# Graph layer on one core: an edge's source, place and weight binned as three packed bf16 patterns in place of five values

### What does this kernel compute?

```python
# x (6250, 256) f32; src, dst (200000,) i32, dst sorted; edge_weight (200000,) f32
xn = layernorm(x)
g  = segment_sum(edge_weight[:, None] * xn[dst], src, 6250)          # the edges
x  = x + g + linear_attention(xn)                                     # softmax over nodes, batch norm
x  = x + moe(layernorm(x))                                            # 8 experts, top 2, GELU
```

### What does the change do?

An edge now has three values of 16 bits, each held as a bf16 bit pattern. The first (`idb`) packs the source within its block (7 bits), the place in the window plus one (8 bits) and bit 30 of the weight's f32 pattern. The second is the upper half of the weight (`w1b`). The third is the lower half plus 128 with bit 14 of the upper half left out as the diff shows. `NV` goes from 5 to 3, so `R` and `bp` have 147 columns where they had 245. The values are taken apart again on VectorE in a new piece of the binning at step `UNPACK_AT`, and `dve_decode` only copies and converts. The preparation of the values, before round 0, has other operations on VectorE, one on GpSimd where there were two, and one on ScalarE where there were three.

```diff
-    NV = 5
+    NV = 3
+    ID, TOP, REST = range(3)
+    FARTHEST = 254
+    UNPACK_AT = LAST_AT + 3
-        self.values = (self.srcb, self.relb, self.w1b, self.w2b, self.w3b)
+        self.values = (self.idb, self.w1b, self.w2b)
...
-    def act_parts(self, act, n):
-        if n == 0:
-            act.wait_ge(self.e_in, 48)
-            self.nc.scalar.copy(self.w1b[:, :], self.ew).then_inc(self.w_cast, 1)
-        else:
-            act.wait_ge(self.w_left, n)
-            self.nc.scalar.copy((self.w2b, self.w3b)[n - 1][:, :], self.rest).then_inc(self.w_cast, 1)
+    def act_parts(self, act):
+        act.wait_ge(self.e_in, 48)
+        self.nc.scalar.copy(self.w1b[:, :], self.ew_top).then_inc(self.w_cast, 1)
     def pool_parts(self, pool):
-        nc.gpsimd.tensor_tensor(self.rest, self.ew, self.w1b[:, :], ALU.subtract).then_inc(self.w_left, 1)
-        pool.wait_ge(self.w_cast, 2)
-        pool.wait_ge(self.w_left, 1)
-        nc.gpsimd.tensor_tensor(self.rest, self.rest, self.w2b[:, :], ALU.subtract).then_inc(self.w_left, 1)
+        pool.wait_ge(self.w_cut, 1)
+        self.nc.gpsimd.tensor_scalar(self.w2b[:, :].bitcast(U16), self.rest, float(P), None, ALU.add)\
+            .then_inc(self.w_rest, 1)
... (dve_lists, last piece)
-        self.link(dve, nc.vector.tensor_single_scalar(self.src_i, self.src_i, P - 1, op=ALU.bitwise_and))
-        self.link(dve, nc.vector.tensor_copy(self.srcb[:, :], self.src_i))
+        nc.vector.tensor_single_scalar(self.rest, self.ew_bits, 0xBFFF, op=ALU.bitwise_and).then_inc(self.w_cut, 1)
+        nc.vector.tensor_single_scalar(self.src_i, self.src_i, P - 1, op=ALU.bitwise_and)
+        self.link(dve, nc.vector.tensor_scalar(self.bit14, self.ew_bits, 0x4000, 1, ALU.bitwise_and,
+                                               ALU.logical_shift_left))
+        nc.vector.tensor_tensor(self.idb[:, :].bitcast(U16), self.src_i, self.bit14, ALU.add)
... (dve_relate)
+        self.link(dve, nc.vector.tensor_scalar(self.dst_f, self.dst_f, float(self.FARTHEST), float(P), ALU.min,
+                                               ALU.mult))
+        ids = self.idb[:, :].bitcast(U16)
+        self.link(dve, nc.vector.tensor_tensor(ids, ids, self.dst_f, ALU.add))
... (dve_share)
-            for v in ((0, 1, 2), (3, 4))[late]:
+            for v in ((0, 1), (2,))[late]:
                 nc.vector.tensor_tensor(self.R[:, s % 2, 0:b - a, v, :, :], onehot[:, a:b, k, :, :],
                                         self.of_pairs(self.values[v], q, k, a, b), ALU.mult)
...
-            nc.vector.tensor_tensor(self.next_rows[:, :, :], self.raw[:, 0:GN, 1, :].rearrange("p k b -> p b k"),
-                                    lows.to_broadcast([P, NB, GN]), ALU.add).then_inc(self.rows_ready, 1)
+            near = self.dst_of[:, 0:GN, :]
+            self.next_link(dve, q, nc.vector.tensor_scalar(near, self.bits[self.ID][:, 0:GN, :], 23, 255,
+                                                           ALU.arith_shift_right, ALU.bitwise_and))
+            nc.vector.scalar_tensor_tensor(self.next_rows[:, :, :], near.rearrange("p k b -> p b k"), 1.0,
+                                           lows.to_broadcast([P, NB, GN]), ALU.max, ALU.add).then_inc(self.rows_ready, 1)
+        if n == self.UNPACK_AT:
+            dve.wait_ge(self.kept, (q + 1) * CB)
+            ids, top, rest = self.bits
+            w, sign = self.weight_of[:, :, :], self.sign_of[:, :, :]
+            nc.vector.tensor_scalar(self.src_of[:, :, :], ids, 16, P - 1, ALU.arith_shift_right, ALU.bitwise_and)
+            nc.vector.tensor_scalar(self.dst_of[:, GN:CB, :], ids[:, GN:CB, :], 23, 255, ALU.arith_shift_right,
+                                    ALU.bitwise_and)
+            nc.vector.tensor_scalar(sign, ids, 17, 0x4000, ALU.arith_shift_right, ALU.bitwise_and)
+            self.next_link(dve, q, nc.vector.tensor_scalar(w, rest, 16, 0xFFFF, ALU.arith_shift_right, ALU.bitwise_and))
+            self.next_link(dve, q, nc.vector.tensor_scalar(w, w, -float(P), 0.0, ALU.add, ALU.max))
+            self.next_link(dve, q, nc.vector.tensor_tensor(w, w, sign, ALU.bitwise_or))
+            self.next_link(dve, q, nc.vector.tensor_tensor(w, w, top, ALU.bitwise_or))
     def dve_decode(self, dve, q):
-        dve.wait_ge(self.kept, (q + 1) * CB)
-        self.next_link(dve, q, nc.vector.tensor_tensor(self.part[:, :, :], raw[:, :, 2, :], raw[:, :, 3, :], ALU.add))
-        nc.vector.tensor_copy(self.recb[:, :, 0:CB], raw[:, :, 0, :].rearrange("p k b -> p b k"))
-        nc.vector.tensor_copy(self.recd[:, :, :], raw[:, GN:CB, 1, :].rearrange("p k b -> p b k"))
-        nc.vector.tensor_tensor(self.scale[:, :, :], self.part[:, :, :].rearrange("p k b -> p b k"),
-                                raw[:, :, 4, :].rearrange("p k b -> p b k"), ALU.add).then_inc(self.decoded, 1)
+        nc.vector.tensor_copy(self.recb[:, :, 0:CB], self.src_of[:, :, :].rearrange("p k b -> p b k"))
+        nc.vector.tensor_scalar_add(self.recd[:, :, :], self.dst_of[:, GN:CB, :].rearrange("p k b -> p b k"), -1.0)
+        nc.vector.tensor_copy(self.scale[:, :, :], self.weight_of[:, :, :].bitcast(F32).rearrange("p k b -> p b k"))\
+            .then_inc(self.decoded, 1)
```

More of the change, by code:

```diff
@@ L10 @@
 I32 = mybir.dt.int32
+U16 = mybir.dt.uint16
 U32 = mybir.dt.uint32
@@ L123 @@
     assert LAST_AT < NB
-    LINKS = 1 + LP + 2 + 2 + 1 + CB + 1
+    UNPACK_AT = LAST_AT + 3
+    assert UNPACK_AT < NB
+    LINKS = 1 + LP + 2 + 2 + 1 + CB + 1 + 4
     def __init__(self, nc, st, above, iota49, iota128, ident, low_i):
@@ L128, in __init__ @@
         NV, NE = self.NV, self.NE
-        self.srcb = st.sb("srcb", [P, ET], BF16)
         self.blk = st.sb("blk", [P, ET], BF16)
-        self.relb = st.sb("relb", [P, ET], BF16)
+        self.idb = st.sb("idb", [P, ET], BF16)
         self.w1b = st.sb("w1b", [P, ET], BF16)
         self.w2b = st.sb("w2b", [P, ET], BF16)
-        self.w3b = st.sb("w3b", [P, ET], BF16)
-        self.values = (self.srcb, self.relb, self.w1b, self.w2b, self.w3b)
+        self.values = (self.idb, self.w1b, self.w2b)
         self.cmin = st.sb("cmin", [P, NCH])
@@ L155, in __init__ @@
         self.raw = st.sb("raw", [P, CB, NV, NB])
-        self.ones_f = self.raw[0:NCH, 0, :, :].rearrange("p v b -> p (v b)")[:, 0:P]
-        self.diag = self.raw[0:NCH, 0, :, :].rearrange("p v b -> p (v b)")[:, P:P + NCH]
+        self.ones_f = self.raw[0:NCH, 0:2, :, :].rearrange("p k v b -> p (k v b)")[:, 0:P]
+        self.diag = self.raw[0:NCH, 0:2, :, :].rearrange("p k v b -> p (k v b)")[:, P:P + NCH]
+        self.bits = [self.raw[:, :, v, :].bitcast(I32) for v in range(NV)]
         self.recb = st.sb("recb", [P, NB, NE], BF16)
@@ L160, in __init__ @@
         self.scale = st.sb("scale", [P, NB, CB])
-        self.part = st.sb("part", [P, CB, NB])
+        self.src_of = st.sb("src_of", [P, CB, NB], I32)
+        self.dst_of = st.sb("dst_of", [P, CB, NB], I32)
+        self.sign_of = st.sb("sign_of", [P, CB, NB], I32)
+        self.weight_of = st.sb("weight_of", [P, CB, NB], I32)
         self.next_rows = st.sb("next_rows", [P, NB, GN], I32)
@@ L167, in __init__ @@
         self.ew = RH[:, 0:2 * ET].bitcast(F32)
-        self.rest = RH[:, 2 * ET:4 * ET].bitcast(F32)
+        self.ew_bits = RH[:, 0:2 * ET].bitcast(I32)
+        self.ew_top = RH[:, 0:2 * ET].rearrange("p (t h) -> p t h", h=2)[:, :, 1]
+        self.bit14 = BH[:, 4 * ET:6 * ET].bitcast(I32)
+        self.rest = BH[:, 6 * ET:8 * ET].bitcast(I32)
         self.dst_f = SL[:, 0:2 * ET].bitcast(F32)
@@ L174, in __init__ @@
         self.w_cast = st.sem("w_cast")
-        self.w_left = st.sem("w_left")
+        self.w_cut = st.sem("w_cut")
+        self.w_rest = st.sem("w_rest")
         self.pe_c = st.sem("pe_c")
@@ L226, in sp_windows @@
             sp.dma_start(self.win0[:, i, :], xn_dram[bass.ds(first, P), :]).then_inc(self.win_in[0], 16)
-    def act_parts(self, act, n):
-        if n == 0:
-            act.wait_ge(self.e_in, 48)
-            self.nc.scalar.copy(self.w1b[:, :], self.ew).then_inc(self.w_cast, 1)
-        else:
-            act.wait_ge(self.w_left, n)
-            self.nc.scalar.copy((self.w2b, self.w3b)[n - 1][:, :], self.rest).then_inc(self.w_cast, 1)
-    def pool_parts(self, pool):
-        nc = self.nc
-        pool.wait_ge(self.e_in, 48)
-        pool.wait_ge(self.w_cast, 1)
-        nc.gpsimd.tensor_tensor(self.rest, self.ew, self.w1b[:, :], ALU.subtract).then_inc(self.w_left, 1)
-        pool.wait_ge(self.w_cast, 2)
-        pool.wait_ge(self.w_left, 1)
-        nc.gpsimd.tensor_tensor(self.rest, self.rest, self.w2b[:, :], ALU.subtract).then_inc(self.w_left, 1)
+    def act_parts(self, act):
+        act.wait_ge(self.e_in, 48)
+        self.nc.scalar.copy(self.w1b[:, :], self.ew_top).then_inc(self.w_cast, 1)
+    def pool_parts(self, pool):
+        pool.wait_ge(self.w_cut, 1)
+        self.nc.gpsimd.tensor_scalar(self.w2b[:, :].bitcast(U16), self.rest, float(P), None, ALU.add)\
```

(27 more changed lines are left out.)

### What does the profiler show before the change?

How to read it: one execution, slowest core, us unless ns; L and a number is a source line. 1 busy time by engine, 2 the same in 40 slices (tenths; PEclk the granted TensorE clock), 3 DMA queues, 4 the chain that set the end, 5 groups by cost and what they waited for, 6 DMA issues and landing times. The chain is left out here.

```text
span 2352.1 us, 36388 instructions
## 1 busy us (share of the span) xinstructions
PE 2069.7 (88%) x11866; PEld 1773.7 (75%) x11866; DVE 1470.4 (63%) x2686; ACT 1228.0 (52%) x3612; POOL 1416.8 (60%) x1282
## 2 busy tenths in 40 slices
PE   5788689998999899989998899989999993788885
PEld 3576568987898779878987798779879992666663
DVE  6784477758775877578757885788567767000113
ACT  5530154555455545554555455555556662555553
POOL 1001677667766776677667766776666640666663
PEclk9998899999999999999999999999999996999998
DMA  7523533332223222332333222322233332233446
GB/s 254 173 64 127 167 104 108 108 103 81 79 84 88 84 81 84 84 88 80 85 86 88 77 85 85 90 76 85 85 101 114 116 95 79 81 122 113 129 145 196
DMA packets 131072, 245.41 MB, mean 104 GB/s; under 512 B 26645, under 2 KB 78628, under 8 KB 130888
## 3 DMA queue, kind: packets, MB, share of 16 engines
q0 software_dynamic: 59584, 161.78, 23.5%
q1 hardware_dynamic: 64860, 74.91, 9.9%
q10 hardware_dynamic: 6444, 6.40, 0.8%
HBM read 198.18 MB, written 45.77 MB: 104 GB/s over the span
## 5 line engine op out<-in xcount | busy, mean ns | idle before, releaser
L1164 POOL DMA_INDIRECT edge_G<-xn_scratch,edge_row_i x1029 | 1161.6, 1129 | 491.1 <-issue 256.7
L1264 ACT ACTIVATE edge_weighted<-edge_hots,bins_scale 128x128 f32<-128x128 bf16 x2401 | 738.6, 391 | 51.9 <-DVE edge_row_hots L1321 51.9
L1255 ACT COPY edge_A<-edge_ap 128x512 f32<-128x512 f32 x343 | 201.1, 586 | 731.8 <-PE edge_ap L1214 558.2
L1227 PE MATMUL edge_op<-edge_G,edge_weighted 128*128 128x256 f32 x2058 | 509.0, 383 | 24.8 <-DVE all_xn L1334 22.8
L1316 DVE TENSOR_TENSOR edge_hots<-bins_iota128b,bins_recb 128x1024 bf16<-128x1024 bf16 x343 | 237.2, 692 | 370.6 <-PE edge_ap L1214 276.7
L1227 PEld LDWEIGHTS edge_op<-edge_G,edge_weighted 128*128 128x128 f32 x2058 | 364.7, 190 | 68.4 <-DVE all_xn L1334 27.3
L1231 PE MATMUL edge_op<-bins_win,edge_A 128*128 128x256 f32 x1568 | 384.0, 389 | 36.5 <-issue 32.6
L1214 PEld LDWEIGHTS edge_ap<-edge_weighted,edge_row_hots 128*128 128x128 f32 x2744 | 360.3, 194 | 47.0 <-issue 20.1
L1214 PE MATMUL edge_ap<-edge_weighted,edge_row_hots 128*128 128x128 f32 x2744 | 370.7, 279 | 12.2 <-ACT edge_weighted L1264 10.1
L1231 PEld LDWEIGHTS edge_op<-bins_win,edge_A 128*128 128x128 f32 x1568 | 303.3, 195 | 86.6 <-issue 38.4
L1231 PE MATMUL edge_op<-edge_win,edge_A 128*128 128x256 f32 x1176 | 285.6, 386 | 29.0 <-issue 26.1
(11 more groups left out here) (293 smaller groups left out, 2093.1 us busy)
## 6 DMA issues: line engine op xcount, KB each, us to landing
edge_G<-xn_scratch,edge_row_i POOLq DMA_INDIRECT x1029
exp_ys<-ys_scratch SPq DMA_DIRECT2D x12, 1024.0 KB
ln_xin<-in_x SPq DMA_DIRECT2D x12, 512.0 KB, 5.8
xn_scratch<-ln_xnb ACTq DMA_DIRECT2D x12, 512.0 KB, 6.6
xnT_scratch<-ln_xT SPq DMA_DIRECT2D x12, 512.0 KB, 7.2
mix_xg<-xn_scratch SPq DMA_DIRECT2D x12, 512.0 KB, 3.9
mix_ek<-xnT_scratch SPq DMA_DIRECT2D x12, 512.0 KB, 4.7
mix_xg<-in_x SPq DMA_DIRECT2D x12, 512.0 KB, 3.8
```

Source lines behind the costliest of these rows:

```text
L1164: pool.indirect_dma_start(out=G[:, t % AHEAD, i, :], out_offset=None, in_=xn_dram, in_offset=bass.IndirectOffsetOnAxis(ap=row_i[:, q % 2, ...
L1227: nc.tensor.matmul(op[j][:, :], weighted[:, j, i, :], G[:, rb, i, :], start=i == 0, stop=False)
L1255: nc.scalar.copy(A[:, j, :, :].rearrange("p c s -> p (c s)"), ap[j][:, :]).then_inc(a_kept, 1)
L1264: last = nc.scalar.activation(weighted[:, t % 2, i, :], hots[:, t % 2, i // 2, :, i % 2], ACT.Copy, scale=scale[:, b, i:i + 1])
```

### What were the times without the change?

| what | value |
| --- | --- |
| median of 3 runs | 2209.93 us (2209.76 to 2211.77) |
| profiled execution, its span | 2352.1 us |
| TensorE matmul busy | 2069.7 us (88%) |
| VectorE busy | 1470.4 us (63%) |
| ScalarE busy | 1228.0 us (52%) |
| GpSimd busy | 1416.8 us (60%) |
| TensorE busy in 1000 to 1220 us | 207.76 of 220 us, granted clock 0.99 |
| VectorE busy in 1000 to 1220 us | 166.29 of 220 us |
| binning matmul L353 | 1568 instructions, 209.0 us busy in all |

### What was expected?

The prediction took TensorE to bound steps beside the edge products: minus 45 (edge steps), minus 5 (round 0), plus 6 (unpacking), plus 2 (preparation), about minus 42 us, giving 2167 us, range 2145 to 2190.

### Did it help?

Run time went down by 3.2%.

The changed kernel takes 2141.22 us (median of 4 runs, 2137.68 to 2142.47) where the kernel before takes 2209.91 us (4 runs). The ratio is 0.968, with a 95% interval of 0.9668 to 0.9691: 68.7 us less.

What follows compares the result with a forecast made beforehand.

Steps and rivals of the forecast that it cites:

- TensorE bounds a binning step: Edge steps: each of 1344 binning matmuls, 110 ns, loses 25 to 40 ns at 147 columns, 34 to 54 us in all.
- the binning beside the attention: Round 0: 224 binning matmuls lie in the attention, where perhaps 5 us of gain come through.
- VectorE loses 111 us of work: Two products of 566 ns fewer for each of 98 halves; mostly slack, so no gain beyond TensorE's.
- VectorE as the limit (some 5.2 us): Steps holding the slot reduction: VectorE itself sets the time and gives about 0.5 us, only following TensorE's gain.
- GpSimd caps the gain: Edge steps: three gathers take 4.1 us on average, close under the new 4.5 us of a binning step.
- The unpacking costs 6 us: About ten added VectorE operations a round make one step 1 us too long, six times.
- the preparation about 2 us visible: Before round 0: about 5 us more on VectorE, partly hidden, entered in the sum as plus 2 us.
- The other side, 2218 us,: Weight loads hold matmuls near 100 ns, gathers set the steps, only unpacking and preparation show; slower given 0.06.

### Why the direction was right and the size too small

The forecast was a gain of 42 us, 2167 us with a range of 2145 to 2190 us. The time is 2141.2 us, 68.7 us less, below the range.

**The main cause** of the outcome is that each binning matmul streams 147 columns in place of 245, in a stage in which TensorE sets the step. With the columns put back and nothing else, the kernel took 2198.4 us, 57.1 us more. The second cause is that two VectorE products for each half are gone: with them back alone it took 2175.3 us, 34.1 us more. With both back it took 2219.4 us, 9.9 us more than before. Taken from that kernel in one order, the products give 21.0 us and then the columns 57.1; in the other, the columns 44.1 and then the products 34.1. In either order the columns are the larger part, and all that was added costs 9.9 us. (That these add up to the 68.2 us between the kernels lies in how they are counted and is no check of them.) The traces themselves give a check: of the 54.2 us by which rounds 1 to 5 became shorter, 42 us are the binning steps, at 37 ns a matmul.

**TensorE bounds a binning step, a matmul goes from 110 to about 70 ns, and the weight load may show.** Right, and sized well. A step of nine matmuls went from 4.91 to 4.58 us and one of seven from 4.70 to 4.44 us, 37 ns a matmul, inside the 25 to 40 ns; the weight load is mostly hidden and leaves 75 ns where the stream is 61. The forecast took 45 us for the rounds and 5 us for the binning beside the attention. Putting the columns back cost 47.8 us in the rounds, and 57.1 us in all. That leaves about 9 us outside the rounds for the forecast's 5; the first edge step started 9.0 us later, but that start scatters by up to 6 us from execution to execution, so this part is not well measured.

**VectorE loses 111 us of work, which is slack and only follows TensorE's gain.** This is the step that failed: the sum has no term for it, and it was worth 21 us on top of wide matmuls and 34 us with narrow ones. With the 21 us in it the forecast gain of 42 us would have been 63, near the 68.7 us measured. The gain is not mainly VectorE's time. With slightly more time put back as reductions (196 of 665 ns for 196 of 566), the kernel took 2148.3 us, 27 us less than with the products. The products are tensor_tensor operations with two inputs in SBUF, and beside such work a gather of GpSimd lasts up to 4.19 us where it lasts 0.95 us beside a reduction. A step needs three gathers. With the products back TensorE waited for gathered rows 22 times, 32.2 us in five rounds; with the reductions, and in the changed kernel, not once. A share of busy time can't show this: VectorE had slack, and it was not VectorE's slack that the products used up but the lead of GpSimd's gathers, which is 13.3 us at the start of a round in the changed kernel and 7.2 to 9.2 us with the products back.

One reading inside that step failed as well. The forecast had VectorE as the limit (some 5.2 us) of every step with a slot reduction, worth 0.5 us there. The steps with binning matmuls took 4.69 to 4.92 us before (but for the waits for a gather), and the same with wide matmuls and the two products gone, so VectorE was not their limit. The 0.5 us came in one step of a round, from 5.14 to 4.61 us, 2.6 us in rounds 1 to 5.

**GpSimd caps the gain, at 4.1 us a step of gathers.** The limit was seen, and read as fixed. It moves with what VectorE runs: the mean gather went from 1170 ns before to 1101 ns. Had it stayed, a large part of the gain in columns would have been lost, as the kernel with narrow matmuls and five products shows: it gained 34 us on before and not 69. That is also why the two parts are worth more together than one by one: from the kernel with both back the columns alone give 44.1 us, the products alone 21.0 us, and both 78.2 us.

**The unpacking costs 6 us, the preparation about 2 us visible.** The sum is near what was measured, 9.9 us net for all that is added, but by luck, since the way was another. In rounds 1 to 5 the unpacking stands in steps of 3.91 us, because VectorE can fall behind by one step and catch up; doing it twice cost 1.1 us a round. The step between rounds became shorter, from 5.69 to 5.02 us. Even so rounds 1 to 5 are 5.0 us longer in the kernel with columns and products back than before: at the 17th step TensorE waits for a gather in all five of them, 14.6 us more than a step of 4.91 us in all, where before it did so in two, 6.4 us. Why gathers are later there was not tried. Ahead of the edges the same kernel is 3.7 us later than before (276.3 and 272.6 us), within the scatter. Packing the first value by another sum and a cast changed nothing (2141.6 us), but took VectorE 1 us more and not less, so it does not say what the packing costs. How the 9.9 us divide between unpacking and preparation stays open.

**The other side, 2218 us,** with matmuls held near 100 ns and gathers setting every step, did not come: the one row that decides it is the matmul at 147 columns, 75 ns.

### What carries over to other kernels?

Where one stage has TensorE and GpSimd's indirect DMAs both near the length of a step, work on VectorE with two SBUF inputs has a price even when VectorE has slack: look at how long a gather lasts beside each kind of VectorE operation, and put any estimate of GpSimd's limit together with what VectorE will run then. A long operation that both kernels have can be where the wait shows, while the cause is what ate up the lead ahead of it. Fewer columns in a matmul pay in full only if the next engine can follow the shorter step; here the same change freed both. When the profiled execution is longer than the timed ones (2352 and 2210 us here), take a second profile before reading its totals; single durations of TensorE and VectorE held, the mean gather did not (1129 and 1170 ns).

Steps of a periodic stage, listed by their start times, tell at once which pieces still bound it. Spreading one such piece over six steps in place of four took 21.7 us off, with no work removed.

### What did the runs show of the hardware?

- A gather issued by GpSimd lasted 0.94 to 0.95 us in the changed kernel and in the one with the products back whenever no VectorE operation with two tensor inputs ran beside it (354 gathers), and 1.13 and 1.20 us on average otherwise, up to 4.19 us. Beside a long bf16 tensor_tensor operation it took 2.91 us. One-input shifts on int32 did not hold it (0.95 us).
- A binning matmul with its own weight load costs 111 ns at 245 columns and 75 ns at 147: 9 and 14 ns above the stream at 2.4 GHz. The Trainium skill, TensorE: Matmul & The Clock Gate, "Back-to-back issue gap", gives about 81 ns for 128 columns in a stream of loads and matmuls. The trace does not agree: 75 ns for more columns.
- After TensorE stood idle it came back at a lower clock. In the kernel with the products back, where TensorE waits 1.88 us for a gather until 546.32 us (windows; us, busy us of PE, PEld, DVE, ACT, POOL, then granted clock):

```profile
534.00:544.00 10.00, 8.57 (x51) 7.63 (x50) 9.96 (x12) 5.28 (x16) 8.63 (x5) 1.00 0.19 59
544.00:546.00 2.00, 0.44 (x4) 0.25 (x3) 2.00 (x1) 1.52 (x5) 1.70 (x2) 1.00 0.30 100
546.00:549.00 3.00, 2.68 (x8) 2.26 (x9) 2.96 (x6) 1.12 (x4) 2.47 (x2) 0.68 0.15 44
549.00:552.00 3.00, 3.00 (x16) 2.55 (x15) 2.96 (x4) 0.00 (x0) 2.31 (x3) 0.75 0.28 90
552.00:555.00 3.00, 3.00 (x16) 2.60 (x15) 3.00 (x6) 2.64 (x8) 2.39 (x3) 1.00 0.31 90
```

The granted clock is 1.00 (2.4 GHz) up to the wait and 0.68 and 0.75 on average in the 6 us behind it, which is part of the time at 1.2 GHz. Six matmuls that take 1.46 us otherwise took 2.18 us. The wait thus cost more than its 1.88 us: that step was 7.71 us long where the changed kernel has 4.10.
- A sum of two int32 tensors of 1596 elements took 4.78 us on VectorE, 3.0 ns an element, whether written as uint16 (4777 ns) or as int32 (4776 ns). An int32 `bitwise_or` of two tensors at 343 elements took 0.52 us, 1.5 ns each, and an int32 to uint16 cast of 1596 elements 0.99 us.
